# Two attention and mixture-of-experts layers on one core: routing joined to the row attention, the final norm joined to the last experts

## The edit

- The stacks of q and of k become the two halves of one tile. One DMA loads the same rows of both, so that a batch has 6 instead of 12.
- The routing moves into `attention0`'s block. VectorE waits for the last logits and starts on them; the last batch's statistics come behind `hot`. The constant forms (iotas) are made by POOL in step -2. TensorE computes 9 fp32 matmuls of constants whose results nobody reads ahead of its wait for `hot`, and 12 behind the ranking.
- The one-hot forms have the 32 groups of tokens as their last axis, and the token's number goes into a form of the tile (`numbered`) instead of the place. `in_tile` is made by 4 instructions of 1024 elements. TensorE reads both operands with a step of 32 elements, and waits every 8 matmuls.
- NS is 39: 32 + 8 - 1 tiles. The loops of `experts0` get a tail of three tiles. The clearing of semaphores moves from the routing to POOL's end in `experts0`.
- In `attention1` SP loads the first x1 ahead of the weights; VectorE adds z and x2b in the steps before 0; ACT takes x3 behind the Exp.
- `finish` becomes part of `experts1`'s block: SP waits for the scatters and loads `acc`, and POOL goes on with the roots. ACT starts the block with one Gelu of a constant, and TensorE with 9 matmuls of constants.

```diff
-NS = NTOK // 128 + E8
+NS = NTOK // 128 + E8 - 1
...
-        qs = [sb(f"qs{q}", [128, HP, T], bf16) for q in range(NQ)]
-        ks = [sb(f"ks{q}", [128, HP, T], bf16) for q in range(NQ)]
+        stack = [sb(f"stack{q}", [128, 2, HP, T], bf16) for q in range(NQ)]
+        qs, ks = [s[:, 0] for s in stack], [s[:, 1] for s in stack]
...
         def load_stacks(eng, b, halves):
-            p = b % 2
             for x in halves:
                 row = 64 * x
                 for n in (3, 2, 1):
-                    for dst, c, r0 in ((qs, 0, 0), (ks, 1, 3 - n)):
-                        src = qkd[p][c, r0:r0 + n].rearrange("r (d h) t -> (r d) h t", h=H0)
-                        eng.dma_start(dst[b % NQ][row:row + 8 * n], src[:, HP * x:HP * x + HP, :]
-                                      ).then_inc(stack_in[b % NQ], 16)
+                    parts = qkd[b % 2].rearrange("c r f t -> (c r) f t").rearrange("(k r) (d h) t -> (r d) k h t", r=n, h=H0)
+                    eng.dma_start(stack[b % NQ][row:row + 8 * n], parts[:, 0:6 // n:6 // n - 1, HP * x:HP * x + HP, :]
+                                  ).then_inc(stack_in[b % NQ], 16)
                     row += 8 * n
...
-                    pe.wait_ge(stack_in[b % NQ], 16 * 12 * (b // NQ + 1))
+                    pe.wait_ge(stack_in[b % NQ], 16 * 6 * (b // NQ + 1))
...
+                if i == -2:
+                    for out, pattern, base_ in ((eid, [[0, NT], [1, E8]], -E8), (tid, [[1, NS], [0, E8]], 0),
+                                                (which, [[1, NS], [0, NT]], 0), (lane, [[1, 128], [0, NT]], 0)):
+                        g.iota(out[:], pattern=pattern, base=base_, channel_multiplier=0, allow_small_or_imprecise_dtypes=True)
+                    g.iota(number[:], pattern=[[128, NT]], base=-NTOK // 2, channel_multiplier=1,
+                           allow_small_or_imprecise_dtypes=True).then_inc(iotas, 1)
...
+            def stream(n):
+                for _ in range(n):
+                    mm(psR[:, 5, 0:128], ident[:], A["ones"][:], start=True, stop=True)
+
+            stream(9)
+            pe.wait_ge(hot_sb, 1)
+            rank_tokens(nc, pe, rank, A["onesb"], A["below"], hot, ranked)
+            stream(12)
+            pe.wait_ge(inner_sb, 1)
+            for t in range(NT):
+                if t % 8 == 0:
+                    pe.wait_ge(inner_sb, t // 8 + 2)
+                last = mm(psO[:, 0:NS], in_tile[:, :, t], numbered[:, :, t], start=(t == 0), stop=(t == NT - 1))
+            last.then_inc(listed, 1)
...
-                    if s == 1 and G is not None:
+                    if s == 1 and G is not None and G < NB - 1:
                         statistics(G)
...
+            dve.wait_ge(lg_sb, NB)
             link(v.tensor_reduce(top[:], logits[:], AX.X, ALU.max))
...
+            statistics(NB - 1)
             dve.wait_ge(hot_sb, 1)
             dve.wait_ge(ranked, 1)
...
-            wide = [128, NT, NS]
-            v.tensor_tensor(of_tile[:], which[:].unsqueeze(1).broadcast_to(wide), outerf[:].unsqueeze(2).broadcast_to(wide),
-                            ALU.is_equal)
-            for t in range(NT):
-                ins = v.tensor_scalar(in_tile[:, t, :], lane[:], innerf[:, t:t + 1], number[:, t:t + 1], ALU.is_equal, ALU.mult)
-                if t % 4 == 3:
-                    ins.then_inc(one_hot, 1)
+            wide = [128, NS, NT]
+            link(v.tensor_tensor(of_tile[:], which[:], outerf[:].unsqueeze(1).broadcast_to(wide), ALU.is_equal))
+            v.tensor_tensor(numbered[:], of_tile[:], number[:].unsqueeze(1).broadcast_to(wide), ALU.mult).then_inc(inner_sb, 1)
+            for c in range(NT // 8):
+                ts = slice(8 * c, 8 * c + 8)
+                v.tensor_tensor(in_tile[:, :, ts], lane[:, :, ts], innerf[:, ts].unsqueeze(1).broadcast_to([128, 128, 8]),
+                                ALU.is_equal).then_inc(inner_sb, 1)
...
         @block.sync
         def _(sp):
+            x1v = x1d.rearrange("(b t p) d -> b p t d", t=2, p=128)
+            sp.dma_start(x1t[0][:], x1v[0]).then_inc(x1_in[0], 16)
             for dst, src in ((wqk[:], wqkvT[:, 0:2 * D]), (wvg[:, 0:D], wqkvT[:, 2 * D:]), (bcol[:], qkvb_col), (wof[:], off),
...
+                if N is not None and i < 0:
+                    dve.wait_ge(x1_in[N % 2], 16 * (N // 2 + 1))
+                    dve.wait_ge(y_in[N % 2], 32 * (N // 2 + 1))
+                    if N >= 2:
+                        dve.wait_ge(x2_sb, N - 1)
+                    v.tensor_tensor(z[N % 2][:], x1t[N % 2][:], yg[N % 2][:], ALU.add).then_inc(z_sb, 1)
...
+            sp.wait_ge(added, 16 * C * E8)
+            for g in range(NG):
+                sp.dma_start(fx[g][:], av[g]).then_inc(fx_in[g], 16)
...
-            pool.wait_ge(added, 16 * C * E8)
+            for g in range(NG):
+                pool.wait_ge(ve_sb, g + 1)
+                nc.gpsimd.tensor_tensor(rs[:, g, :], ve[:, g, :], A["mhalf"][:, 0:G, 0], ALU.pow).then_inc(rs_sb, 1)
...
+            a_.activation(table[:], A["zero"][:, 0:1], ACT.Gelu_apprx_tanh)
             act.wait_ge(c_in, 64)
...
+            for _ in range(9):
+                mm(psZ[1][:, 0:128], A["ident"][:], A["ones"][:], start=True, stop=True)
             pe.wait_ge(w_in, 32 * E8)
```

More of the change, by code:

```diff
@@ L133, in attention0 @@
              "pre_ps pre_sb").split())
+        top, same, first = sb("top", [128, NT, 1]), sb("same", [128, NT, E8]), sb("first", [128, NT, 1])
+        hot = sb("hot", [128, NT, E8], bf16)
+        eid, tid = sb("eid", [128, NT, E8]), sb("tid", [128, NS, E8])
+        cnt, tiles = sb("cnt", [128, E8], i32), sb("tiles", [128, E8])
+        ends, base = sb("ends", [128, E8]), sb("base", [128, 1, E8])
+        token_place = sb("place", [128, NT, E8])
+        slotf = sb("slotf", [128, NT, 1])
+        past, texp = sb("past", [128, NS, E8]), sb("texp", [128, NS, 1])
+        lane, which = sb("lane", [128, 128, NT], f16), sb("which", [128, NS, NT], f16)
+        number = sb("number", [128, NT], f16)
+        inner, outer = sb("inner", [128, NT], i32), sb("outer", [128, NT], i32)
+        innerf, outerf = sb("innerf", [128, NT], f16), sb("outerf", [128, NT], f16)
+        in_tile, of_tile = sb("in_tile", [128, 128, NT], f16), sb("of_tile", [128, NS, NT], f16)
+        numbered = sb("numbered", [128, NS, NT], f16)
+        rank = psR[:, 0, 0:(NT + 1) * E8].rearrange("p (t e) -> p t e", e=E8)
+        iotas, step, hot_sb, ranked, inner_sb, listed = (
+            sem(n) for n in ("iotas", "step", "hot_sb", "ranked", "inner_sb", "listed"))
         block = ctx.enter_context(nc.Block())
@@ L755, in tiles @@
                 body(Quad(0, k))
-            with eng.Fori(1, NS // 4) as j:
+            with eng.Fori(1, ROUNDS - 1) as j:
                 for k in range(4):
                     body(Quad(j, k))
+            for k in range(TAIL):
+                body(Quad(ROUNDS - 1, k))
         @block.sync
@@ L778, in _ @@
                                         ).then_inc(x_in[n % 4], 16)
+            for s in A["a0_sems"]:
+                pool.sem_clear(s)
         @block.tensor
@@ L881, in _, with round @@
             weights(Quad(0, 1))
-            def round(j, last=False):
+            def round(j):
                 for k in range(4):
-                    if not last or k < 2:
-                        weights(Quad(j, k + 2))
+                    weights(Quad(j, k + 2))
                     square(Quad(j, k))
             round(0)
-            with dve.Fori(1, NS // 4 - 1) as j:
+            with dve.Fori(1, ROUNDS - 1) as j:
                 round(j)
-            round(NS // 4 - 1, True)
+            for k in range(TAIL):
+                if k + 2 < TAIL:
+                    weights(Quad(ROUNDS - 1, k + 2))
+                square(Quad(ROUNDS - 1, k))
 H1 = 4
@@ L998, in _ @@
                 L, N, P, V, K, M, E, F, X = stages(i)
-                if L is not None:
+                if L is not None and L >= 1:
                     if L >= 2:
@@ L1057, in _ @@
                     load(L)
-                if P is not None:
-                    if P == 0:
+                if P is not None and i >= 0:
+                    if i == 0:
                         pool.wait_ge(w_in, 16 * 8)
```

266 lines of the change are left out of this document (98 added, 168 removed).

## The computation

```python
x = norm(x + attention(x))
x = norm(x + sum_e mask[e] * square(relu(x @ fc[e])) @ proj[e])        # one expert per token
x = norm(x + window_attention(x))
x = norm(x.at[idx].add(score[idx] * (gelu(ln(x[idx]) @ fc1 + b1) @ fc2 + b2)))   # 512 tokens per expert
```

## Where the time went without the edit

| what | value |
|---|---|
| median of three runs | 755.43 us |
| profiled execution, its own time | 757.44 us |
| span of the profile | 755.7 us |
| mean granted clock of TensorE | 0.853 of full speed |
| busy: TensorE, VectorE, ScalarE, POOL | 540.7, 426.2, 334.1, 393.1 us |
| DMA | 72950 packets, 57.70 MB |

### Profiler output for the unedited kernel

The page is one execution under the profiler, slowest core; times in us unless marked ns, Lnnn a source line. Parts: engine busy times, 40 slices in busy tenths (PEclk is TensorE's granted clock), DMA queues, the critical chain, the costliest instruction groups (busy, mean ns, idle before and its releaser), DMA issues. The chain is left out here.

```text
span 755.7 us, 15995 instructions
## 1 busy us (share of the span) xinstructions
PE 540.7 (72%) x5471; PEld 359.4 (48%) x5473; DVE 426.2 (56%) x1106; ACT 334.1 (44%) x712; POOL 393.1 (52%) x642
## 2 busy tenths in 40 slices
PE   3769989999999626999738999999600148878300
PEld 2235555565555325999725777777400024434100
DVE  2656876878785254555417788888358831110005
ACT  1045765777767502555324666665300004443106
POOL 5244754656545404444175777773263035887634
PEclk9988998999999856999957999999755558998855
DMA  4656876767520001222221122221154011323327
GB/s 115 123 124 151 168 169 133 157 128 131 129 42 18 15 9 38 66 67 67 50 66 32 44 58 58 68 54 30 43 208 37 0 24 39 41 45 39 28 30 211
DMA packets 72950, 57.70 MB, mean 76 GB/s; under 512 B 15633, under 2 KB 62641, under 8 KB 72881
## 3 DMA queue, kind: packets, MB, share of 16 engines
q1 hardware_dynamic: 64648, 47.32, 26.9%
q0 software_dynamic: 7936, 9.07, 7.5%
q10 hardware_dynamic: 296, 0.41, 0.3%
HBM read 36.96 MB, written 19.55 MB: 75 GB/s over the span
## 5 line engine op out<-in xcount | busy, mean ns | idle before, releaser
L599 DVE TENSOR_REDUCE a_mx<-a_psR 128x6 f32<-128x768 f32 x128 | 121.9, 954 | 46.4 <-PE a_psR L322 44.6
L511 ACT ACTIVATE a_pr<-a_psR 128x768 f32<-128x768 f32 x128 | 103.5, 810 | 66.4 <-PE a_psR L335 65.6
L251 POOL TENSOR_SCALAR_AFFINE_SELECT a_pr<-a_pr 128x512 f32<-128x512 f32 x128 | 80.4, 635 | 91.3 <-ACT a_pr L511 91.1
L777 POOL DMA_INDIRECT e_xt<-x1d,source x40 | 38.2, 956 | 54.8 <-PE e_psX L788 33.7
L1659 POOL DMA_INDIRECT acc<-e_ot,ids x32 | 50.8, 1588 | 21.2 <-issue 8.5
L1651 POOL DMA_INDIRECT e_xg<-tab,ids x32 | 31.2, 976 | 50.3 <-POOLq L1373 40.9
L314 PE MATMUL a_psR<-a_maskA,identb 128*128 128x256 bf16 x256 | 53.1, 292 | 3.9 <-issue 2.8
L1018 POOL DMA_INDIRECT a_yg<-ys,slot x32 | 36.0, 1124 | 22.3 <-POOLq L732 14.9
L332 PE MATMUL a_psR<-a_qs,a_ks 50*128 50x256 bf16 x256 | 36.2, 280 | 13.3 <-DMA a_qs<-a_mlo 10.9
L1686 DVE TENSOR_TENSOR e_ot<-e_psZ,e_xg 128x512 f32<-128x512 f32 x8 | 5.5, 691 | 71.0 <-PE e_psZ L1752 36.1
L342 PE MATMUL a_psO<-a_pr,a_va 128*32 128x256 f32 x512 | 41.6, 397 | 4.5 <-ACT a_onT L503 2.8
(11 more groups left out here) (304 smaller groups left out, 1401.1 us busy)
## 6 DMA issues: line engine op xcount, KB each, us to landing
qkd<-a_hml SPq DMA_DIRECT2D x16, 384.0 KB, 4.4
fcs<-in_fc SPq DMA_DIRECT2D x16, 256.0 KB, 5.5
a_qs<-qkd SPq DMA_DIRECT2D x31, 96.0 KB
a_ks<-qkd SPq DMA_DIRECT2D x31, 96.0 KB
ys<-e_yt SPq DMA_DIRECT2D x40, 64.0 KB, 1.5
x1d<-a_x SPq DMA_DIRECT2D x16, 128.0 KB, 2.0
pjs<-in_pj SPq DMA_DIRECT2D x8, 256.0 KB, 6.0
a_x1t<-x1d SPq DMA_DIRECT2D x16, 128.0 KB
```

What stands on the lines that cost most here:

```text
L251: g.affine_select(out=diagonal, in_=diagonal, pattern=[[0, 4], [1, 128]], compare_op=ALU.is_ge, fill=0.0, base=0, channel_multiplier=-1).t ...
L511: a.activation(pr[s][:, :, 0:3, :].rearrange("p x k q -> p x (k q)"), psR[:, r:r + 2, 0:384], ACT.Exp).then_inc(probs, 1)
L599: v.tensor_reduce(mx[b % 2][:, :, 2 * u:2 * u + 35:17], psR[:, r:r + 2, 0:384].rearrange("p x (k c) -> p x k c", c=128), AX.X, ALU.max).th ...
L777: pool.indirect_dma_start(xt[n % 4][:], None, x1d, bass.IndirectOffsetOnAxis(ap=source[:, n:n + 1], axis=0)).then_inc(x_in[n % 4], 16)
```

## Measured

The kernel now needs 3.3% less time.

The change made the kernel faster: 731.41 us median of four runs (727.89 to 733.59) against 755.46 (755.4 to 756.83), ratio 0.967, 95% interval 0.963 to 0.971. Two later sets of the same kernel gave 728.28 and 727.88, ratios 0.965 (0.961 to 0.968) and 0.966 (0.965 to 0.968). The forecast was 735.0, in a range from 727 to 742. The profiled execution took 727.89, with a span of 726.2. One run of experiment 12 (734.0 us) was in a slower state and is left out of that experiment's median.

What follows compares the result with a forecast made beforehand. TensorE was taken to bound row and window attention in steady state, leaving seams, serial routing and two starts to gain. Terms summed to -20.4 us: 757.44 to 737.0 profiled, 735.0 median, range 727 to 742.

Steps and rivals of the forecast that it cites:

- Seam and forms: Routing moved inside the attention's block: -5.85 us at the seam; one-hot forms at the f16 rate, 3.96 us: -4.65.
- TensorE ahead of the ranking: Routing: 9 constant matmuls before the wait for hot and 12 behind the ranking: 0 us, ends -1.8 and +1.45.
- rival (d): Matmuls ahead of a stage keep TensorE's clock up: ranking gains 1.8, Experts 1 some 3; 730.2 us, chance 0.11.
- The list: Routing: the list's matmuls now read both operands with a 64-byte step: +0.6 us, ends 0 and +4.5.
- Rival (a): Routing: TensorE's strided reads become the bound of the list; 738.9 us at its upper end, chance 0.14.
- 39 tiles: First experts: 39 tiles of slots, saving one tile's period: -1.94 us.
- Paired loads: Row attention's start: paired stack loads take half of TensorE's waits for batches 0 and 1: -2.2 us, ends 0 and -3.9.
- Rival (c): Row attention's start: the startup loads end with the transfer alone, so no gain; 737.2 us, chance 0.13.
- Window attention: Start with x1 loaded first: -1.5 us, ends 0 and -2.2; step order of x3 and Exp: 0, ends -1 and +1.
- Experts 1: Second experts' start: table load and 9 matmuls ahead of TensorE's wait: 0 us, ends 0 and -5.28.
- The end: Last scatter to first final load: SP waits for the scatters itself: -4.9 us, ends -3 and -5.5.
- Slower by loads (e): Paired loads move bytes less well, row attention becomes bound by loads; about 813 us at three times the load time, chance 0.05.

Runs made afterwards that it cites:

- experiment 12: Changed kernel with the row attention's bulk loads spread, the last experts' gathers dealt out and 10 matmuls of constants ahead of the first experts: 725.61 us, ratio 0.963.
- 6: Changed kernel with one operand of each one-hot form in fp32 instead of f16: 734.23 us.
- 1: The changed kernel again with no edit, as the measure for the runs beside it: 728.28 us.
- 9: The changed kernel a third time with no edit, as the measure for the runs beside it: 727.88 us.
- 2: Changed kernel without the 9 and 12 matmuls of constants around the ranking: 730.22 us.
- 10: Changed kernel in which POOL, not SP, waits for the last scatters and then wakes SP through a semaphore: 730.31 us.
- 7: Changed kernel with two unused sets of 32 matmuls added behind the list, one reading with a 64-byte step, one densely: 734.05 us.
- 4: Changed kernel with the x3 activations back ahead of the Exp on ScalarE in the window attention: 733.42 us.
- 5: Changed kernel with the window attention's start as before (x1's first load behind the weights, z and x2b on POOL in all steps): 735.84 us.
- 11: Changed kernel with the last experts' gathers dealt out, 20 instead of 16 ahead of the first scatter, and five buffers instead of four: 729.69 us.

## Looking back

### Why the prediction was right, point by point

- *Seam and forms: right.* L665 follows the copy at once, and the forms took 4.06 of the forecast 3.96; 6 shows why.
- *TensorE ahead of the ranking: rival (d), half of it.* I took 0 between -1.8 and +1.45. It is -1.6 in the profiles of after, 1 and 9, and 2 gives it back. The other end exists too: in 10 the matmuls ran at the lower clock and held the ranking up (it started 0.82 us behind the end of `hot`, 0.07 in the profile of after).
- *The list: +0.6 was about +0.1.* Rival (a) has its mechanism right, since the reads pace the list, and its price wrong: 24 of the 32 reads lie beside the forms and the last 8 (0.70 us) beside 1.2 us of VectorE. The rule of the Trainium skill, "Advanced Engine Details and Errata" ("SBUF Cachelines"), agrees with 7 (2.25 times).
- *39 tiles: right in size.* -1.94 forecast, -1.7 to -2.8 in the stretch of the runs without other edits there. No run goes back to 40 tiles alone.
- *Paired loads: the term whose mechanism failed.* "Half of each wait" did not come: the first wait rose from 1.13 to 3.67 and the second fell from 2.79 to 1.84, with the start of batch 1 no earlier (30.68 against 30.29). Rival (c) describes it: the transfer decides. Up to the logits of the fourth batch the profile of after is 0.6 us late (112.1 against 111.5); it gains 2.7 behind that, 1.8 of them at the stall at 114 us with the lower clock behind it. The 2.1 us of the table are no more than this stage's spread from profile to profile.
- *Window attention: the term that was mis-sized.* I priced the order of x3 and Exp by TensorE's 78.02 of 80 in the steady part, "0, ends -1 and +1". The stage's last steps have no such cover: -4.7 by 4, -6.0 in the table. About 1 us of it is lost again in the steady part. The start gave -2.1 of a forecast -1.5, and 5 gives 1.6 back.
- *Experts 1: right in the main.* The matmuls ahead of the wait did not keep the clock up: in the profile of after it was 1.00 from 596 to 598 us, while TensorE waited, and 0.50 from 599 to 605, when the data had come; in 1 it was 0.50 from 598 to 605. The first scatter came 25.1 to 25.2 behind the first gather in six of the profiles with the same gathers, as before, and 24.0 to 24.5 in five.
- *The end: -5.9 for -4.9.* The load is issued 1.70 us behind the end of the last scatter's issue (703.14 to 704.84), so the landing is shorter than the 2.5 that I took.
- *Slower by loads (e): no.* TensorE is busy 39.36 of 40 us from 160 to 200, DMA share 0.70.

The three medians fell by 24.1, 26.7 and 25.5 us, the forecast by 20.4. That it came as near as that is partly luck, since errors of opposite sign add up: about 2 us too many for the loads; too few for the ranking (1.6), for the end (1.0) and for the order of x3 and Exp (about 3.3).

### What to carry to other kernels

Price a change of order in a pipeline's last steps by themselves: the engine that covers it in the steady part has run out of work there. A seam between stages is read from the last needed result to the first instruction that uses it, and a wait for that result alone is worth nearly the whole of it. Fewer DMA issues gained nothing here where the transfer ended last. Small urgent rows beside a bulk load on full DMA engines can cost more than TensorE's wait for them, where its clock falls behind that wait: 2.38 us of wait and about 3.4 us at half the clock in the profile of 1.

### What the runs showed of the hardware

- A matmul of 39 columns with both operands at a step of 64 bytes took 0.088 us, dense 0.039, both at a granted clock of 0.50 (run 7). At 1.00 the strided ones started 0.084 us apart, no faster; dense ones at 1.00 were not measured.
- Elementwise forms with two operands of 1024 elements took 0.62 us with both in f16 and 1.16 with one in fp32.
- In the profile of 6 the granted clock was 0.50 from 116 to 120 us while TensorE was busy for 4.00 of 4 us, behind a stretch of 1.44 busy in 4: this stall cost more than its length. In 2, with 2.68 busy in 4, the clock stayed at 1.00.
- In the second experts' start ScalarE's first output (4.72 us idle in the profile of after, 4.50 in 11) is put down to "remote"; POOL issued gathers during all or most of that time. It was not settled what it waited for.
